# Splitting two more shared-expert chunks into three fp32r products, with the routing choices, the weight splits and the opening moved

### Which function is being tuned?

```python
x = x + attn(layernorm(x))            # 16 heads of 16; 64 exponential random features per head
                                      # (num / den from sums over the sequence), then Wo
x = x + xattn(layernorm(x), ctx)      # softmax over 77 context rows, x + attended, then Wo
x = x + ffn(layernorm(x))
# ffn:
shared = (silu(x @ sg.T) * (x @ su.T)) @ sd.T * sigmoid(x @ sgate.T)      # 704 hidden
probs  = softmax(x @ gate_w.T)                                           # 16 experts
rw, sel = top_k(probs, 2); rw = rw / rw.sum()
out = sum over the 2 chosen experts of rw * (silu(g) * h) @ w_down + shared   # g, h = split(x @ w_gate_up)
```

### Which lines change?

- Shared chunks 1 and 2 take the split form (CS = 1). The 17 weight splits run while chunk 0 ends, in the order WORDER, into which the waits are translated by WAT; the high token parts of chunks 0 to 2 have a place of their own, and the expert weights load once the gates of chunk 2 are done.
- The routing of the first 28 tiles (EARLY) runs in the drain, ahead of the last chunk's logits; the last 4 tiles (LATE) follow, and what is left runs in chunk 1.
- The drain's order of matmuls on PE is changed.
- The opening: PE runs 27 dummy matmuls before the first transposes and 8 after them, waits for the identity alone and not for the biases, and the first tokens load in two halves.

```diff
-CS = 3
+CS = 1
+NU = 3
+EARLY, LATE = (0, T - TPC), (T - TPC, T)
...
-NFIRST = 5
+NFIRST = 4
+NWARM = 27
+NKEEP = 8
...
+        WORDER = [0, 1, 2, 3, 4, 5, 11, 6, 7, 12, 8, 9, 13, 10, 14, 15, 16]
+        WAT = [WORDER.index(i) + 1 for i in range(3 * NF - 1)]
...
         def x_hi(u):
-
+            if isinstance(u, int) and u < NU:
+                return SPLIT[:, 7168 + 2 * CT * u:8192 + 2 * CT * u].rearrange("p (k n) -> p k n", k=KD)
             return XS[:, :, bass.ds((u - 2) * CT, CT)]
...
         # sync
-            sp.dma_start(X[:, 0:TPC, :], tok(x, 0)).then_inc(ld_x[0], 16)
+            for i in range(2):
+                sp.dma_start(X[:, 2 * i:2 * i + 2, :], tok(x, 0)[:, 2 * i:2 * i + 2, :]).then_inc(ld_half[i], 16)
...
             sp.wait_ge(eid_rdy, 1)
+            sp.wait_ge(g_ps, NF * NU)
...
         # scalar
+                act.dma_start(IDENT[:, :], ident_d).then_inc(ld_ident, 16)
...
             copy_x2(last)
+            act.wait_ge(x3t_save, 16 * (CS + 1))
+            split_x(CS)
             copy_x3(last - 1)
             exp_s(last)
             copy_lt(last - 1, pF[1])
             copy_p(last)
+            act.wait_ge(probe_max, 1)
+            exp_gates(EARLY)
             silu(0, 2)
             silu(0, 3)
+            act.wait_ge(o_ps, 2 * CH)
+            for i in WORDER[0:6]:
+                act.copy(r32(WSPLIT[i][1]), WSPLIT[i][0]).then_inc(w_hi, 1)
+            silu(0, 4)
+            for i in WORDER[6:]:
+                act.copy(r32(WSPLIT[i][1]), WSPLIT[i][0]).then_inc(w_hi, 1)
             copy_x3(last)
-            silu(0, 4)
             copy_lt(last, pT[1])
-
-            act.wait_ge(probe_max, 1)
+            silu(0, 5)
+
+            act.wait_ge(probe_max, 2)
+            exp_gates(LATE)
             act.activation(SIG[:, :], LOG[:, :, E], ACT.Exp, scale=-1.0).then_inc(rt_a, 1)
...
         # tensor
+            def keep_warm(n):
+                for i in range(n):
+                    mm(pF[0][:, 0:P], EPS[:, :], EPS[:, :])
...
             t1(c)
+            if d is None:
+                keep_warm(NKEEP)
...
-            pe.wait_ge(ld_first, 16 * NFIRST)
+            pe.wait_ge(cleared, 3)
+            keep_warm(NWARM)
+            pe.wait_ge(ld_ident, 16)
             body1(0, None, None, 0)
-            pe.wait_ge(ld_prep, 16 * NPREP)
-            pe.wait_ge(r_ready, 1)
...
                 for f in range(1, NF):
                     gate_up_s(u, f)
+                    if f == 1 and isinstance(u, int) and u == CS:
+                        counts()
...
             pe.wait_ge(x2, 2 * CH)
-            for f in range(3):
-                down(0, f)
+            down(0, 0)
+            down(0, 1)
             t3(last)
+            down(0, 2)
+            router(last, pT[1])
+            gate_up(0, 5)
+            logits_t(last, pT[1])
             down(0, 3)
-            gate_up(0, 5)
-            router(last, pT[1])
             down(0, 4)
-            logits_t(last, pT[1])
-            pe.wait_ge(x3t_save, 16 * 2)
-            gate_up(1, 0)
+            begin_s(CS)
             down(0, 5)
...
-            shared(1, lambda u: gate_up(u, 0))
-            shared(2, begin_s)
             for u in range(CS, CB):
                 shared_s(u, u < CB - 1)
...
         # vector
+            row_ends()
             second_residual(last - 2)
...
             second_residual(last - 1)
+            split_x(CS)
             third_norm(last - 1)
...
             logits(last - 1, pF[1])
+            less_max(EARLY)
+            probabilities(EARLY)
             hid(0, 2)
             second_residual(last)
+            hid(0, 3)
+            choice_max(EARLY, 2, M1)
             third_norm(last)
-            hid(0, 3)
+            first_choice(EARLY, True)
             hid(0, 4)
-            dve.wait_ge(ld_late, 16 * NLATE)
+            second_choice(EARLY)
+            for i in WORDER[0:4]:
+                w_split(i)
             logits(last, pT[1])
-            less_max()
+            less_max(LATE)
             hid(0, 5)
-            gates_and_probabilities()
-            shared_out(0)
-            for f, stage in enumerate((first_choice, second_choice, weights, running_counts, first_slots, slots)):
-                hid(1, f)
+            for i in WORDER[4:6]:
+                w_split(i)
+            probabilities(LATE)
+            first_choice(LATE)
+            second_choice(LATE)
+            shared_gate()
...
+            rounds = (((6, 7, 8), first_round), ((9, 10), running_counts), ((11, 12), first_slots),
+                      ((13, 14), lambda: split_x(CS + 1)), ((15,), fifth_round), ((16,), slots))
+            for f, (order, stage) in enumerate(rounds):
+                hid_s(CS, f, lambda i=WORDER[order[0]]: w_split(i))
+                for n in order[1:]:
+                    w_split(WORDER[n])
                 stage()
-            shared_out(1)
-            for f in range(NF):
-                hid(2, f)
-                if f == 0:
-                    tile_experts()
-                for i in range(2 * f, min(2 * f + 2, NW)):
-                    w_split(i)
-                if f == 2:
-                    split_x(CS)
-            shared_out(2)
-            for u in range(CS, CB):
+            shared_out(CS)
+            for u in range(CS + 1, CB):
                 for f in range(NF):
-                    hid_s(u, f, (lambda i=NW + f: w_split(i)) if u == CS else (lambda: None))
+                    hid_s(u, f)
+                    if u == CS + 1 and f == 0:
+                        tile_experts()
```

More of the change, by code:

```diff
@@ L265, in logit_view @@
             return bank[:, P:2 * P].rearrange("p (j n) -> p j n", j=TPC)
+        ld_ident = sem("ld_ident")
         ld_first = sem("ld_first")
@@ L275, in decoder_layer @@
         ld_attn = sem("ld_attn")
-        ld_x = [sem(f"ld_x{i}") for i in range(4)]
+        ld_half = [sem(f"ld_half{i}") for i in range(2)]
+        ld_x = [None] + [sem(f"ld_x{i}") for i in range(1, 4)]
         ld_ffn = sem("ld_ffn")
@@ L327, in decoder_layer @@
         ye_out = [[sem(f"ye_out{w}_{i}") for i in range(4)] for w in range(2)]
-        yg_in = ld_w + ld_x + [sem("yg_in7")]
+        yg_in = ld_w + ld_half[0:1] + ld_x[1:] + [sem("yg_in7")]
         yg_had = [16] * 3 + [16, 16, 16 * 2, 16 * (CH - 4), 0]
@@ L563, in _ @@
             with nc.allow_non_contiguous_dma(reason="a few hundred bias values"):
-                for dst, src in ((IDENT[:, :], ident_d), (BQK[:, 1, :], bk.rearrange("(k p) -> p k", p=P)),
+                act.dma_start(IDENT[:, :], ident_d).then_inc(ld_ident, 16)
+                for dst, src in ((BQK[:, 1, :], bk.rearrange("(k p) -> p k", p=P)),
                                  (BVR[:, 0:D], bv[None, :].to_broadcast((P, D))), (BVR[:, D:2 * D], bv[None, :].to_broadcast((P, D))),
@@ L709, in silu, with split_x, exp_gates @@
                 act.activation(SIL[f % 2][P - SF[f]:P, :], pK[f % 2][0:SF[f], :], ACT.Silu).then_inc(silu_rdy, 1)
+            def split_x(u):
+                act.copy(r32(x_hi(u)), x_whole(u)).then_inc(x_hi_rdy, 1)
+            def exp_gates(r):
+                a = slice(r[0] * E, r[1] * E)
+                act.activation(TMP[1][:, a], TMP[0][:, a], ACT.Exp).then_inc(rt_a, 1)
             last = CH - 1
@@ L723, in _ @@
             copy_p(last)
+            act.wait_ge(probe_max, 1)
+            exp_gates(EARLY)
             silu(0, 2)
             silu(0, 3)
+            act.wait_ge(o_ps, 2 * CH)
[4 more added lines that the diff above has]
+                act.copy(r32(WSPLIT[i][1]), WSPLIT[i][0]).then_inc(w_hi, 1)
             copy_x3(last)
-            silu(0, 4)
             copy_lt(last, pT[1])
-            act.wait_ge(probe_max, 1)
+            silu(0, 5)
+            act.wait_ge(probe_max, 2)
+            exp_gates(LATE)
             act.activation(SIG[:, :], LOG[:, :, E], ACT.Exp, scale=-1.0).then_inc(rt_a, 1)
-            act.activation(TMP[1], TMP[0], ACT.Exp).then_inc(rt_a, 1)
-            silu(0, 5)
-            act.wait_ge(o_ps, 2 * CH)
-            for f in range(NF):
[L737 to L743, removed]
             def silu_s(u, f):
@@ L768, in shared_s @@
                         split_x(u + 1)
-                    if f == 1 and not isinstance(u, int):
+                    if f == 1 and not (isinstance(u, int) and u >= CB):
                         split_x(u + 1)
-            silu(2, 0)
-            silu(2, 1)
-            split_x(CS)
-            for f in range(2, NF):
-                silu(2, f)
-            with act.Fori(CS, CB) as u:
+            for u in range(CS, NU):
+                shared_s(u)
+            with act.Fori(NU, CB) as u:
                 shared_s(u)
@@ L873, in k_feat @@
             def k_feat(d, m, par):
+                if isinstance(d, int) and d == 0:
+                    pe.wait_ge(ld_prep, 16 * NPREP)
+                    pe.wait_ge(r_ready, 1)
                 pe.wait_ge(k_sq, 2 * d + m + 1)
@@ L1183, in counts @@
```

(115 more changed lines are left out.)

### What does the profiler show before the change?

The page is one execution under the profiler, slowest core; times in us unless marked ns, Lnnn a source line. Parts: engine busy times, 40 slices in busy tenths (PEclk is TensorE's granted clock), DMA queues, the critical chain, the costliest instruction groups (busy, mean ns, idle before and its releaser), DMA issues.

```text
span 685.8 us, 15564 instructions
## 1 busy us (share of the span) xinstructions
PE 650.9 (95%) x6046; PEld 480.4 (70%) x6047; DVE 405.5 (59%) x917; ACT 283.9 (41%) x540; POOL 225.7 (33%) x242
## 2 busy tenths in 40 slices
PE   2999999989999999998998999999999999999996
PEld 1888888865566666667674555888876666676885
DVE  4565556326678767776435884544555555563688
ACT  2344444446555656542324221324324444444421
POOL 4222224000104432241000037777404656566100
PEclk9999999999999999999999999999999999999999
DMA  7941111100401101111100009732304545452793
GB/s 258 337 188 46 43 43 43 43 4 1 125 4 63 42 21 62 63 62 62 62 32 32 0 28 315 250 108 95 131 21 136 162 147 162 146 162 85 279 363 126
DMA packets 41744, 74.64 MB, mean 109 GB/s; under 512 B 6432, under 2 KB 29920, under 8 KB 40672
## 3 DMA queue, kind: packets, MB, share of 16 engines
q1 hardware_dynamic: 34192, 55.76, 23.4%
q0 software_dynamic: 6528, 17.90, 7.2%
q10 hardware_dynamic: 976, 0.33, 0.2%
HBM read 33.91 MB, written 31.67 MB: 96 GB/s over the span
## 4 chain that ended last, share of the span: by engine, by line
PE 82%; DVE 11%; issue 2%; ACT 2%; DMA 1%; POOL 0%; DVEq 0%; ACTq 0%; POOLq 0%
PE pO L818 26%; PE pK L818 21%; PE pF L818 17%; PE pT L818 11%; PE pT L1302 2%; PE pT L1023 2%; DVE X L1841 2%; DMA BQK<-in_bq 1%; PE pT L838 1%; DVE ln_st L1369 1%; PE pF L1323 1%; DVE ARENA L1379 1%; DVE ARENA L1472 1%; DVE X L1606 1%; DVE ARENA L1469 1%
## 5 line engine op out<-in xcount | busy, mean ns | idle before, releaser
L549 POOL DMA_INDIRECT slots_x<-XN,SLOT x64 | 66.2, 1034 | 70.0 <-DVE SLOT L1728 50.9
L464 POOL TENSOR_SCALAR ln_ve<-ln_mv 128x4 f32<-128x4 f32 x24 | 5.7, 236 | 231.3 <-DVE ln_mv L1373 230.1
L818 PE MATMUL pO<-SPLIT 128*128 128x256 f32 (+2 forms) x456 | 74.7, 311 | 4.0 <-DVE SPLIT L1632 2.6
L818 PE MATMUL pT<-SPLIT 128*128 128x256 f32 (+1 forms) x480 | 75.7, 310 | 0.0
L818 PEld LDWEIGHTS pT<-SPLIT 128*128 128x128 f32 x480 | 66.0, 192 | 10.7 <-issue 5.3
L818 PEld LDWEIGHTS pO<-SPLIT 128*128 128x128 f32 (+1 forms) x456 | 64.7, 191 | 11.4 <-DVE SPLIT L1632 3.2
L818 PE MATMUL pK<-ARENA,XN 128*64 x288 | 65.9, 382 | 2.1 <-DVE XN L1791 1.3
L709 ACT ACTIVATE WQO<-pK 128x512 f32<-128x512 f32 (+1 forms) x48 | 28.5, 596 | 66.6 <-PE pK L818 64.2
L556 POOL DMA_INDIRECT rows_y<-KVN,DEST x36 | 37.2, 1034 | 52.0 <-ACT KVN L797 43.0
L818 PEld LDWEIGHTS pK<-ARENA,XN 128*64 128x64 f32 x288 | 38.0, 137 | 23.2 <-issue 6.3
L818 PE MATMUL pK<-SPLIT 128*128 128x512 f32 x180 | 47.1, 396 | 0.0
(11 more groups left out here) (237 smaller groups left out, 1498.1 us busy)
## 6 DMA issues: line engine op xcount, KB each, us to landing
slots_x<-ARENA SPq DMA_DIRECT2D x13, 720.0 KB, 6.3
XN<-slots_x SPq DMA_DIRECT2D x18, 520.0 KB, 3.6
X<-in_x SPq DMA_DIRECT2D x8, 512.0 KB, 6.4
XN<-ARENA SPq DMA_DIRECT2D x8, 512.0 KB, 3.3
XT<-ARENA SPq DMA_DIRECT2D x8, 512.0 KB, 3.1
ARENA<-in_wgu SPq DMA_DIRECT2D x2, 2048.0 KB, 15.0
XN<-rows_y SPq DMA_DIRECT2D x4, 1024.0 KB, 7.8
ARENA<-rows_y SPq DMA_DIRECT2D x4, 1024.0 KB, 17.0
```

Source lines behind the costliest of these rows:

```text
L549: pool.indirect_dma_start(pairs_x, bass.IndirectOffsetOnAxis(ap=SLOT[:, j, t:t + 1], axis=0), XN3T[:, t, 2 * j:2 * j + D + 2], None).then_ ...
L818: return pe.matmul(out_, lhsT, rhs, start=start, stop=stop, **kw)
```

### What were the times without the change?

| what | value |
|---|---|
| median of 3 runs | 688.48 us (687.1 to 688.99) |
| profiled execution | 687.79 us, span 685.8 us |
| PE busy | 650.9 us, 95% |
| VectorE (DVE) busy | 405.5 us, 59% |
| ScalarE (ACT) busy | 283.9 us, 41% |
| GpSimd (POOL) busy | 225.7 us, 33% |
| chain that ended last | PE 82%, DVE 11%, issue 2%, ACT 2%, DMA 1% |

### Faster or slower?

Run time went down by 0.63%.

The kernel after took 683.36 us (median of 10 runs, 681.89 to 685.3), the kernel before in the same runs 687.54 us (685.77 to 689.81): a ratio of 0.9937, 95% interval 0.992 to 0.9954, or 4.2 us less. The profiled execution spans 681.0 us, before 685.8.

What follows compares the result with a forecast made beforehand. The prediction took TensorE to bound the kernel where the change acts. From 688.5 us it took 10.8 (split form), 1.5 (drain) and 4 (opening), and added 4 of stalls: about 676 us, 669 to 683 in 8 of 10 cases.

Steps and rivals of the forecast that it cites:

- The price of the split form: Shared expert chunks 1 and 2: 23.9 us per split chunk against 29.3 plain, 5.4 a chunk, 10.8 in all.
- Stalls of VectorE in the drain and chunks 1 and 2: Drain and chunks 1 and 2: TensorE stalls because VectorE lacks room and moved steps stand ahead; 4 us charged.
- The opening: Kernel's start, first transposes and key product: waiting for the identity alone, on a TensorE already at work, brings about 4 us.
- the mechanism: Opening: 1 to 2 us from starting earlier, without the bias wait, and 2 to 3 from faster transposes and products.
- The earlier start: Opening: first transposes, which waited until 11.84 us for an unused bias, start sooner, bringing 1 to 2 us.
- The drain: Drain ahead of chunk 1: its first matmuls no longer stand behind the whole routing, bringing 1 to 2 us.

### Why was the prediction right or wrong?

Forecast was 676 us (669 to 683), and faster with a chance of 0.92. It was faster, by 4.2 us of the 12 expected: 683.36 us instead of 687.54. The main cause is that in chunks 1 and 2 of the shared expert VectorE's work, and no longer TensorE's, set the time: 10.8 us were taken off for them and 2.7 came.

- **The price of the split form: right.** A plain chunk was put at 29.3 us, a split one at 23.9; the undisturbed chunk 3 after takes 24.09.
- **Stalls of VectorE in the drain and chunks 1 and 2, put at 4 us: the step that failed.** The sum took 10.8 us off TensorE's path for the split form, as if TensorE still set the pace there, and put 4 back. Chunks 1 and 2 together went from 62.3 us (32.91 + 29.39) to 59.6 (29.66 + 29.93), 2.7 us less: 8.1 of the 10.8 us were missing there, where 4 had been charged. In these two chunks alone TensorE stood 5.4 us waiting for VectorE, and the products of chunk 2 took 3.4 us longer than those of chunk 3 (27.47 us busy against 24.09). In chunk 1 VectorE is busy 26.1 us of 29.7, more than a split chunk's 24. In chunk 2 it is busy only 17.5 us of 29.9, but its last routing steps, the output of chunk 1 and two steps of 2.55 us that count block boundaries stand together in the first 10 us, between hidden products that TensorE needs. The forecast compared VectorE's busy time with the chunk's length and never asked in what order its work stood. With those two steps alone moved to chunk 3 the kernel took 679.13 us and chunk 2 25.24. With the running counts of chunk 1, 4.3 us, done twice on top of that, the time rose by 4.0 us, so VectorE sets chunk 1 too.
- **The clock was not in the sum.** Behind waits of 1.59 and 2.46 us for VectorE the granted clock fell to its lower level, and the gate and up products behind them took 2.4 to 2.9 us instead of 1.5. With dummy matmuls that filled the first wait and cut the second to 1.80 us the clock stayed at its upper level, and chunk 2 took 1.5 us less (681.9 us in all, which the spread does not tell apart from 683.36). The fall goes with the waits, though not every such wait brings one, and it costs time only where VectorE is not behind anyway.
- **The opening, put at 4 us: it brought 1.4 in the profiled execution.** Half of the mechanism was right: on a TensorE already at work the first key product takes 1.63 us instead of 2.93. The earlier start did not come there: the transposes no longer wait for a bias, but VectorE stood before them, waiting until 9.6 us for weights that its next instruction in order needed. In three other executions of the same opening the weights were there at 7.10 to 8.87 us instead of 8.98, and the first key product started at 12.67 to 14.43 us instead of 15.82 (before: 15.21), but of up to 3.2 us at most 1.5 were left at chunk 3 (55.11 to 56.56 us; before: 57.88). With the normalization put ahead of the weights the first key product came at 13.11 us and chunk 3 at 56.55. A wait of VectorE for GpSimd, itself held by a late load, and a stretch near 43 us in which TensorE stood took the early start back. With both removed chunk 3 started at 53.15 us. The forecast said that all later chunks shift with the first one, and did not look for what else ends at a time of its own.
- **The drain, put at 1 to 2 us: it brought about 0.6 in the profiled execution, and that was a good one.** The kernel after is 1.4 us ahead in front of it and 1.95 us ahead at the second gate of chunk 1. The wait of 1.84 us at its end is gone, and with it the slow gate behind that wait, 1.7 us that count above as a gain of chunk 1. In its place TensorE's waits for the normalization grew from 2.4 to 4.3 us. In five of seven traces of this drain the clock fell behind one or two of these waits, and the drain took 1.0 to 2.2 us longer than before. That the routing steps moved into it lengthened these waits is argued from VectorE's order, not tried.

In sum: 1.4 from the opening, 0.6 from the drain and 2.7 from chunks 1 and 2 make 4.7 of the 4.8 us by which the two profiled executions differ.

### What carries over to other kernels?

When one engine's work gets shorter, lay out the other engine's work for that stretch in its order and count, between each two results that the first engine waits for, how long it takes; a busy share of 58% (17.5 of 29.9 us) hid a block that cost 4 us. Spread long steps that are needed only later over stretches with room, here into chunk 3. An earlier start is worth only what the next wait with a time of its own (a load, a store burst) lets through, so list those before counting on it. And compare several executions before giving a microsecond to an edit: the same opening began its first key product anywhere from 12.67 to 15.82 us.

### What did the runs show of the hardware?

- A short wait can cost more than its length. A wait of 2.46 us was followed by 2.96 us at a granted clock of 0.50, one of 5.4 us by 5.25 us at 0.50, and in plain float32 one of 1.84 us by a gate of 3.54 us instead of 1.9 (0.53). But it does not happen each time: the same wait of 1.87 us was followed by the lower clock in five traces and not in two, one of about 1.6 us in four and not in one. The Trainium skill, "TensorE: Matmul & The Clock Gate", section "HAM oscillation — how this bites in real kernels", describes a kernel whose waits for DMA between bursts of matmuls bring the slow clock back, so that each next burst starts cold. Here the waits are for VectorE; the traces agree for most of these waits, with the numbers just given, and not for all.
- In six traces TensorE stood for 0.3 to 1.3 us near 43 us without a wait that the trace shows, soon after it entered its loop, right behind stores to clear the expert slots that moved about 420 GB/s; with the stores held back, in one trace, it did not. The traces do not show what it waited for. The Trainium skill, "Runtime: NRT & Kernel Launch", section "Instruction fetch mechanics", says that an engine's sequencer fetches its instructions by a DMA queue of its own and that a taken branch out of the loaded part stalls until the target is fetched. That would fit the stores' part in it; no run here shows it directly.
